# One stage for values, decay and heads in a selective-scan mixer

**Profile.** The page is one execution under the profiler, slowest core; times in us unless marked ns, Lnnn a source line. Parts: engine busy times, 40 slices in busy tenths (PEclk is TensorE's granted clock), DMA queues, the critical chain, the costliest instruction groups (busy, mean ns, idle before and its releaser), DMA issues. The chain is left out here.

```text
span 1957.3 us, 34090 instructions
## 1 busy us (share of the span) xinstructions
PE 1837.4 (94%) x11718; PEld 1609.3 (82%) x11718; DVE 1473.8 (75%) x2462; ACT 1131.6 (58%) x2010; POOL 1378.1 (70%) x1858
## 2 busy tenths in 40 slices
PE   5949999999999999999999999998975999999997
PEld 5938888888888888888888888886873788888886
DVE  7957787788778778788778778775565577778774
ACT  5946666666666666666666666665424333434442
POOL 4838878878878878888887887885543566566663
PEclk9969999999999999999999999999987999999998
DMA  4554344244344434435335343433646311122200
GB/s 149 208 170 106 72 92 103 68 86 94 81 84 87 89 73 98 86 68 107 76 74 105 68 87 73 77 62 78 189 149 227 107 50 59 55 59 59 65 22 22
DMA packets 139598, 180.45 MB, mean 92 GB/s; under 512 B 44688, under 2 KB 84912, under 8 KB 139440
## 3 DMA queue, kind: packets, MB, share of 16 engines
q1 hardware_dynamic: 139440, 178.44, 37.6%
HBM read 135.64 MB, written 42.76 MB: 91 GB/s over the span
## 5 line engine op out<-in xcount | busy, mean ns | idle before, releaser
L611 POOL TENSOR_SCALAR mix_dec<-mix_cum,c_cumT 128x256 f32<-128x256 f32 (+1 forms) x1024 | 416.0, 425 | 203.3 <-DVE mix_ps_c L796 194.3
L655 PE MATMUL mix_ps_c<-mix_bc 128*128 128x128 f32 (+1 forms) x3072 | 525.8, 262 | 5.9 <-DVE mix_m_l L804 3.4
L788 DVE TENSOR_TENSOR mix_bc<-mix_ps_p,mix_bc 128x512 fp32r<-128x512 f32 x512 | 353.9, 691 | 210.8 <-ACT mix_bc L752 150.7
L655 PEld LDWEIGHTS mix_ps_c<-mix_bc 128*128 128x128 f32 x3072 | 477.5, 189 | 26.1 <-issue 12.3
L759 ACT ACTIVATE mix_m_h<-mix_ps_c 128x384 fp32r<-128x384 f32 x512 | 239.5, 492 | 353.2 <-DVE mix_ps_c L796 341.7
L75 PE MATMUL mix_ps_p<-m_xh,mix_w_h 128*128 128x512 f32 x1024 | 405.0, 395 | 13.3 <-DVE mix_w_l L770 10.4
L77 PE MATMUL mix_ps_p<-m_xh,mix_w_l 128*128 128x512 f32 x1024 | 403.4, 394 | 0.0
L76 PE MATMUL mix_ps_p<-m_xl,mix_w_h 128*128 128x512 f32 x1024 | 401.4, 392 | 0.0
L617 POOL TENSOR_TENSOR mix_dec<-mix_dec,mix_mask 128x512 f32<-128x512 f32 x256 | 330.9, 1292 | 21.4
L796 DVE TENSOR_TENSOR mix_ps_c<-mix_ps_c,mix_dec 128x384 f32<-128x384 f32 x512 | 272.6, 559 | 11.2 <-PE mix_ps_c L655 1.3
L804 DVE TENSOR_TENSOR mix_m_l<-mix_ps_c,mix_m_h 128x384 fp32r<-128x384 f32 x512 | 259.3, 545 | 27.7 <-ACT mix_m_h L759 27.5
(11 more groups left out here) (246 smaller groups left out, 3344.4 us busy)
## 6 DMA issues: line engine op xcount, KB each, us to landing
mix_cum<-cum_scratch SPq DMA_DIRECT2D x64, 1024.0 KB, 8.9
vT_scratch<-e_vs SPq DMA_DIRECT2D x16, 512.0 KB, 2.9
val_scratch<-e_vtok SPq DMA_DIRECT2D x16, 512.0 KB, 2.6
mix_w_raw<-w_bc SPq DMA_DIRECT2D x32, 256.0 KB, 3.9
mix_vst<-val_scratch SPq DMA_DIRECT2D x128, 64.0 KB, 8.4
mix_vT<-vT_scratch SPq DMA_DIRECT2D x64, 128.0 KB, 2.6
y_scratch<-mix_yst SPq DMA_DIRECT2D x128, 64.0 KB, 1.8
out_yb<-y_scratch SPq DMA_DIRECT2D x64, 128.0 KB, 2.8
```

The costliest lines, as they stand in the source:

```text
L611: last = pool.tensor_scalar(dec[t % 3][:, s, c * SEQ:c * SEQ + w], cum[i % 3][:, j, s * SEQ + c * P:(s + 1) * SEQ], ncumT[:, tile, g * GH ...
L655: return pe.matmul(ps_c[:, s, c * SEQ:c * SEQ + SEQ - c * P], bc[t % 2][:, keys, 0, own], bc[t % 2][:, queries, 1, seen], start=c == 1 and ...
L788: v.tensor_tensor(bc[t % 2][:, 1, b, :], ps_p[(2 * t + b) % PB][:], f32(bc[t % 2][:, 0, b, :]), ALU.subtract).then_inc(bl_done, 1)
```

**Old kernel.**

| | before |
|---|---|
| median of 3 runs | 1961.93 us (1958.06 to 1962.22) |
| profiled execution: time | 1959.11 us |
| its span in the trace | 1957.3 us |
| PE busy | 1837.4 us (94%) |
| DVE busy | 1473.8 us (75%) |
| ACT busy | 1131.6 us (58%) |
| POOL busy | 1378.1 us (70%) |
| mean granted clock of TensorE | 0.973 |

**Reference program.**

```python
proj = x @ W_in.T                     # x: the normalised input
val, gate, Bp, Cp, dt = split(proj)   # 512, 512, 32*128, 32*128, 32 columns
val = silu(conv1d(val, conv_w) + conv_b)          # 4 taps along the sequence, by channel
ld = softplus(dt + dt_bias) * -exp(A_log)         # 32 heads
cum = cumsum(ld)                                  # along the sequence
M = (C @ B.T) * exp(where(causal, cum_l - cum_m, -inf))   # for each head and sequence
Y = M @ val + D_param * val                       # 16 channels for each head
out = (Y * silu(gate)) @ W_out.T                  # then x + out, and the expert layer
```

**Modification.** The three blocks become one, `stage_heads`. The units begin right behind the projection of sequence 15, and the last two sequences' Silu, transposes and copies stand among the first two units. Chunks 0 and 1 of the decay are taken amid the values (slots 9 to 14), chunks 2 and 3 beside units 1 to 10. Weights of group 0 are split in slot 1 (ScalarE) and behind sequences 3, 5, 7 and 9 (GpSimd; before on VectorE). The buffers of the two parts share space where one is done with it, so there are two `cum` buffers instead of three; the units' PSUM banks are the values' banks. The semaphores are cleared, with a barrier, behind the stage. The core of the diff (moved text that is the same in both is left out):

```diff
-def stage_values(nc, d, keep):
+def stage_heads(nc, d, keep):
...
+        CH, MID = 4, 2
+        W = TOK // 2 // CH
+        MIDSLOT = MID * 2 * W // SEQ + 1
...
-        cum = [sc.sb(f"cum{k}", [P, GH, BLK]) for k in range(3)]
+            cum = [sl.sb("cum0", [P, GH, BLK])]
+            cum.append(sl.sb("cum1", [P, GH, BLK]))
+        ps_p = [ps_t, ps_v[0][0]]
+        ps_c = [ps_v[0][1], ps_dt]
+        ps_y = [ps_v[1][0], ps_v[1][1]]
...
         def _(sp):
             def load(i):
                 g, q, k = i // NBLK, i % NBLK, i % 2
-                at_least(sp, dif_done, GH * (i - 2))
+                if g == 0:
+                    sp.wait_ge(cum_out[q * BLK // 2 // W], 32)
+                at_least(sp, dif_done, GH * (i - 1))
...
+            for c in range(2, 4):
+                load_x(c)
+            load_weights(0)
+            for c in range(4, 8):
+                load_x(c)
...
+            for s in range(SLOTS + 2):
+                if s == MIDSLOT + 4:
+                    for c in range(MID):
+                        store_cum(c)
+                if s == SEQS:
+                    sp.wait_ge(xn0_ready, SEQS)
+                    sp.wait_ge(xn1_ready, SEQS)
+                    load(0)
+                store_values(s)
+            sp.wait_ge(vt_done, 2 * SEQS)
+            for k in range(2):
+                sp.wait_ge(vT_out[k], 16 * (SEQS // 2))
+                sp.wait_ge(vtok_out[k], 16 * (SEQS // 2))
+            for i in range(1, ITERS + 3):
+                if i < ITERS:
+                    load(i)
+                if 1 <= i <= ITERS:
+                    load_vT(i - 1)
+                if i + 1 >= MID and i + 1 < CH:
+                    store_cum(i + 1)
...
         def _(pool):
             for n in range(SEQS):
+                if n == SEQS - 1:
+                    pool.wait_ge(xn0_ready, SEQS)
+                    pool.wait_ge(xn1_ready, SEQS)
+                    for k in range(2):
+                        pool.memset(f32(vp[k][:]), 0.0).then_inc(zeroed, 1)
                 pool.wait_ge(acc_done, CT * (n + 1))
...
+                if n in (3, 5, 7, 9):
+                    j = (n - 3) // 2
+                    pool.wait_ge(w_hi, j + 1)
+                    pool.tensor_tensor(w_l[j][:], w_raw[j][:], f32(w_h[j][:]), ALU.subtract).then_inc(w_lo, 1)
...
         def _(pe):
+                if MIDSLOT + 4 <= s < MIDSLOT + 4 + MID:
+                    pe.wait_ge(dt_evac, n)
+                    transpose_cum(s - MIDSLOT - 4, ps_dt[:, SEQ:])
...
+                if t == 0:
+                    pe.wait_ge(conv_step, STEPS * (SEQS - 1))
+                    pe.wait_ge(acc_done, CT * (SEQS - 1))
...
             for t in range(UNITS + 3):
                 if t < UNITS:
                     project(t)
+                if t < 2:
+                    transpose_values(SEQS - 2 + t)
+                if t in (7, 9):
+                    pe.wait_ge(vtok_c0, SEQS)
+                    pe.wait_ge(cumT_done, CPS * ((t - 7) // 2 + MID))
+                    transpose_cum((t - 7) // 2 + MID, ps_o[0])
                 if 1 <= t <= UNITS:
                     scores_and_values(t - 1, t - 3 if t >= 3 else None)
...
         def _(act):
+                if s == 1:
+                    for j in range(GH):
+                        split_weights(0, j)
...
+                if s == MIDSLOT:
+                    act.activation(na[:], a_log[:], ACT.Exp).then_inc(a_exp, 1)
+                    for c in range(MID):
+                        decay_exp(c)
+                    for c in range(MID):
+                        decay_ln(c)
+                if s == MIDSLOT + 2:
+                    for c in range(MID):
+                        decay_scale(c)
...
+                    if t == 0:
+                        silu(SEQS - 1)
+                        copy_rows(SEQS - 2)
+                        exponential(0)
+                    if t == 1:
+                        copy_rows(SEQS - 1)
...
+                if t == 2:
+                    for c in range(MID, CH):
+                        decay_exp(c)
+                if t == 3:
+                    for c in range(MID, CH):
+                        decay_ln(c)
+                if t in (4, 5):
+                    decay_scale(t - 4 + MID)
...
         def _(v):
+                if s == MIDSLOT:
+                    for c in range(MID):
+                        decay_abs(c)
+                if MIDSLOT + 4 <= s < MIDSLOT + 4 + MID:
+                    decay_rows(s - MIDSLOT - 4, ps_dt[:, SEQ:])
...
+                if s == MIDSLOT + 1:
+                    v.wait_ge(a_exp, 1)
+                    v.tensor_scalar(na[:], na[:], -1.0, None, ALU.mult).then_inc(na_done, 1)
+                    for c in range(MID):
+                        decay_softplus(c)
+                if s == MIDSLOT + 3:
+                    v.wait_ge(carry_ready, 1)
+                    for c in range(MID):
+                        decay_scan(c)
...
+                    if t < 2:
+                        copy_rows(SEQS - 2 + t)
...
+                if t == 1:
+                    for c in range(MID, CH):
+                        decay_abs(c)
+                if t in (3, 5):
+                    decay_softplus((t - 3) // 2 + MID)
+                if t in (5, 7):
+                    decay_scan((t - 5) // 2 + MID)
+                if t in (8, 10):
+                    decay_rows((t - 8) // 2 + MID, ps_o[0][:, 0:SEQ])
...
-                nc.clear_and_free_semaphores(Scope.over[before:])
-                nc.all_engine_barrier()
-                stage_mixer(nc, d, keep)
+            stage_heads(nc, d, keep)
+            nc.clear_and_free_semaphores(Scope.over[before:])
+            nc.all_engine_barrier()
```

More of the change, by code:

```diff
@@ L145, in stage_values @@
         vtok_out = [sc.sem(f"vtok_out{k}") for k in range(2)]
[L147 to L155, removed]
-        def live(n):
-            return 0 <= n < SEQS
[L160 to L189, removed]
@@ L211, in _ @@
[L211 to L230, removed]
-                        at_least(pe, conv_step, STEPS * (n - 1))
-                        at_least(pe, acc_done, CT * (n - 1))
-                        at_least(pe, vbuf_done, n - 1)
[L234 to L238, removed]
-                                                    xh[:, kt, cols], xl[:, kt, cols],
-                                                    kt == 0, kt == KT - 1)
-                        last.then_inc(v_done, 1)
[L242 to L254, removed]
@@ new lines, in stage_heads @@
+        carry_ones, carry_ready, a_exp, na_done = (
+            sc.sem(n) for n in ("carry_ones", "carry_ready", "a_exp", "na_done"))
+        az_done, ex_done, ln_done, sp_done, ld_done, cum_done, cumtr_done, cumT_done = (
+            sc.sem(n) for n in ("az_done", "ex_done", "ln_done", "sp_done", "ld_done", "cum_done",
+                                "cumtr_done", "cumT_done"))
+        cum_out = [sc.sem(f"cum_out{c}") for c in range(CH)]
+        const_in, zeroed = sc.sem("const_in"), sc.sem("zeroed")
@@ L514, in stage_mixer @@
         w_in = [sc.sem(f"w_in{j}") for j in range(GH)]
-        cum_in = [sc.sem(f"cum_in{k}") for k in range(3)]
+        cum_in = [sc.sem(f"cum_in{k}") for k in range(2)]
         v_in = [sc.sem(f"v_in{k}") for k in range(2)]
@@ L528, in stage_mixer, with live, chunk @@
         block = ctx.enter_context(nc.Block())
+        def live(n):
+            return 0 <= n < SEQS
+        def chunk(c):
+            return slice(c * W, (c + 1) * W)
         def place(t):
@@ L536, in _, with load_x @@
         def _(sp):
+            xv = d["x"].rearrange("s (c p) d -> p (s c) d", p=P)
+            vT_view = d["vT"].rearrange("(c p) l -> p c l", p=P)
+            by_parity = d["cum"].rearrange("h (s two l) -> two h s l", two=2, l=SEQ)
+            def load_x(c):
+                sp.dma_start(x_sb[:, 4 * c:4 * c + 4, :], xv[:, 4 * c:4 * c + 4, :]).then_inc(x_in[c], 16)
             def load_weights(g):
@@ L576, in _ @@
                 if i == NBLK:
[L577 removed]
+                    wgate.load(sp)
                 if i >= 3:
@@ L626, in _ @@
                                        ).then_inc(vp_done, 1)
+                if t == GH * (NBLK - 1):
+                    pool.wait_ge(cumT_done, CPS * CH)
+                    for c in range(CH):
+                        pool.wait_ge(cum_out[c], 32)
+                    wgate.zero(pool)
                 if t % PH == 1 and t >= 7:
@@ L633, in _, with transpose_values @@
         def _(pe):
-            pe.wait_ge(zeroed, 2)
+            def transpose_values(o):
+                pe.wait_ge(silu_done, o + 1)
+                for c, evac in ((0, vtok_c0), (1, vtok_c1)):
+                    at_least(pe, evac, o)
+                    for ct in range(CT):
+                        last = pe.transpose(ps_o[c][:, ct * P:(ct + 1) * P],
+                                            vs[o % 2][:, ct, c * P:(c + 1) * P], ident[:])
+                    last.then_inc(vt_done, 1)
```

(158 more changed lines are left out.)

468 lines of the change are left out of this document (182 added, 286 removed).

**After the run.** Run time stayed within half a per cent, up by 0.39%.

The changed kernel took 1969.51 us (median of 9 runs, 1963.96 to 1972.97), the kernel before beside it 1961.62 (9 runs): ratio 1.0039, 95% interval 1.0027 to 1.0051. It is slower by 0.4%; 1944 us had been forecast.

What follows compares the result with a forecast made beforehand. The order of three blocks was taken to bound the kernel around the change, with about 48 us of little TensorE work. 38 - 12 - 5 - 3 = 18 us off 1961.9 gave 1944 us, range 1932 to 1955.

Steps and rivals of the forecast that it cites:

- The gain at the seam: Between last projection and first unit: first scores come near 113 us instead of 151, 38 us less.
- The decay amid the values: Values stage, without room: decay's first half and weight splits add about 9.6 us on ScalarE, 6.5 on VectorE; 12 in all.
- The decay beside the units: Beside units, where ScalarE and VectorE have slack: decay's second half and early decay-row loads cost 5 us.
- The barrier and the ramp: Barrier moved to the end of the stage, and the first units' ramp: 3 us together.
- lumps and early loads of the decay row: Beside units: second-half decay work in lumps up to 4 us, and two early loads with little lead; 5 us together.
- The way to slower that was named: Values lumps stall three engines (20 us, not 12); single-lead decay-row loads add 0.4 per iteration (25 over 64): 1970 us; slower 0.05.

**Why the prediction was wrong.**

The forecast was 1944 us (38 us gained at the seam, less 12 for the decay amid the values, 5 for the decay beside the units, 3 for a barrier and a ramp). Measured: 1969.51, slower by 7.9. Of the 26 us between the two, about 11 are a cause that the sum left out, and about 15 are terms that were mis-sized.

**The main cause of the slower outcome is where the change put the group weights in memory**, a term that the sum didn't have. Merging the stages reordered the buffers, and these landed 64 bytes off their old place within 512. The 3072 projection matmuls then followed one another every 234.0 ns on average instead of 230.4, some 11 us in all. Moved back by 64 bytes, with nothing else changed but the place of one 64-byte tensor, the merged kernel took 1956.55 us and was faster than the kernel before (0.9983, 0.9973 to 0.9992). The other way round, the kernel before, with its weights and the buffers behind them shifted by 64 bytes, took 1970.51 instead of 1961.50. What in the memory or in TensorE makes the step 1.6% longer by the address wasn't found.

**Without that, the change is worth about 3 us, not 18**, since three terms were mis-sized:

- *The gain at the seam: 38 forecast, 28.6 measured.* The forecast took the first score as the mark and let it come, near 113 us, behind GpSimd's last convolution step, the first decay tile and its exponential. With all decay left out the score does come at 114.2 us, against 151.0 before, but that it fits is partly luck. GpSimd's last convolution (done at 111.6) does hold the score up, by way of the last sequence's Silu, its copy and a transposition; the decay tile and its exponential come behind the score (117.2). And the first score was the wrong mark. Before, its decay tile was already there, and the score was multiplied with it about as soon as it was done (152.5); now the multiplication on VectorE waits until ScalarE and GpSimd are through with the second unit's tile too. It comes at 123.9 instead of 152.5.
- *The decay amid the values: 12 forecast, 14.8 measured* (first exponential 132.0 with this half, 117.2 without). The forecast added up busy time. In the trace 12.6 of the 14.8 us are two stalls of 6.3 us: ScalarE's 4.9 us of exponentials, logarithms and two table loads in one slot held VectorE for 4.34 us and TensorE for 4.79; four slots later TensorE waited 5.07 us for VectorE's cumulative sum before it could go on. During both waits the granted clock of TensorE fell to 1.2 GHz, and 33 of its 256-column matmuls behind them started every 0.21 us instead of every 0.11, which is about 3 of the 14.8 us (an estimate: 33 times 0.1). Without the decay the granted clock was 1.00, which is 2.4 GHz, from 60 to 104 us.
- *The decay beside the units: 5 forecast, 10.5 measured* (the first group, units 0 to 31, took 162.8 us with it, 152.3 without). The forecast named lumps and early loads of the decay row, and priced them at 5 together; the lumps were not the largest part. SyncE issued the third decay row behind the store of this half's sums, at 167.0 instead of 146.0 us; GpSimd waited 6.8 us for it, and one unit took 8.5 us instead of 4.4. Two units later 2.6 us went while the granted clock was lower (0.66 from 180 to 190 us). Most of the rest went in units 3 to 6, beside which ScalarE does the exponentials, logarithms and scales. The slack of later units doesn't bring such a delay back, since TensorE is full in every unit. How the 10.5 us divide is read from the trace; no run changed the third row or the clock alone.
- *The barrier and the ramp: 3 forecast.* The barrier took 1.0 us. Of the ramp the runs show the second decay row, which is late too: where no lump covers it, one unit takes 8.5 us instead of 4.4 (GpSimd's tile then holds ScalarE for 3.70 us).

28.6 less 14.8, 10.5 and 1.0 leaves 2.3; the kernel with the weights put back gained 3.3. The terms are read from single profiled executions of different kernels and leave out the late second row, so that the two agree so well is partly luck.

**The way to slower that was named was the wrong one.** It had 20 us for the lumps in the values, and 0.4 us in each of 64 iterations from decay rows that come late with two buffers instead of three (with these two terms its sum is 1977 us, and not the 1970 that it gave, which the measured time only seems to confirm). The iteration did get longer (18.9 us instead of 18.8, and 18.7 with the weights put back), but by the step of the matmuls: in the whole run GpSimd waited for a decay row three times, 15.6 us together, all in the first group. Issuing the second of them 14 us earlier left the time at 1969.31.

Two sections of the Trainium skill bear on this. "ScalarE: Activation LUTs", section "What ACT_TABLE_LOAD costs", gives 1283 ns for a load and another 1380 ns of drain for each switch; the trace has 1.28 us for the load and shows no drain beside it (a copy ended at 73.36, the load ran from 73.38, and the next activation began at 74.68). "TensorE: Matmul & The Clock Gate", section "Back-to-back issue gap", gives 518 cycles for 512 columns, about 216 ns, as the gap of a matmul by itself at 2.4 GHz, and about 131 ns for each in a stream of weight loads and matmuls. The trace agrees with neither: the steps here are 230.4 or 234.0 ns at a granted clock of 1.00, and they differ by the address alone.

**What to carry to other kernels.**

When a merge reorders the buffers of an engine-bound loop, compare the step of the same instruction in the two traces before anything else: 3.6 ns, 3072 times, outweighed all that the merge gained, and one moved declaration gave it back. Measure a gained head start at the operation after which nothing waits any more, not at the first one that can run. Mean slack of an engine (80.7 of 120 us) doesn't pay for a lump, or for a load that stands behind a late store, inside a loop in which another engine is full: price each by the iteration that it lands in. And when work is put amid a full stage, look for the wait that it makes for TensorE (two of 5 us here), and not only at the busy time that it adds.

**What the runs showed of the hardware.**

The start address of the weights within 512 bytes changes the pace of a stream of weight loads and 512-column matmuls at a granted clock of 1.00: 230.4 ns from start to start at 384 bytes into 512 and 234.0 at 448, both in two different programs, and 233.0 at 0, in one program in which the buffers behind the weights had moved too. The steps have a pattern of their own at each place: at 384 they spread from 224 to 236 ns, at 448 all but the first two of a unit are 233 to 234, at 0 most are 228 to 233 with 2 in 11 at 241. The steps between scores, whose operands moved by 64 bytes along with the weights in that last program, didn't change (138.8 ns). Only in one kernel were the group weights moved alone; whether the moving operand's place matters as well wasn't tried.

The granted clock of TensorE fell from 2.4 to 1.2 GHz during waits of about 5 us in the values stage (0.57 in 76 to 84 us, 0.52 in 97 to 104), and stayed there for a while after the work had come back.
